# Language model tower: half of the diagonals of B in the recurrence are made by ScalarE instead of GpSimd

**Profile.** The page is one execution under the profiler, slowest core; times in us unless marked ns, Lnnn a source line. Parts: engine busy times, 40 slices in busy tenths (PEclk is TensorE's granted clock), DMA queues, the critical chain, the costliest instruction groups (busy, mean ns, idle before and its releaser), DMA issues.

```text
span 7332.9 us, 118977 instructions
## 1 busy us (share of the span) xinstructions
PE 6326.1 (86%) x39876; PEld 4763.6 (65%) x39877; DVE 5508.8 (75%) x6099; ACT 4539.2 (62%) x8084; POOL 4317.1 (59%) x3001
## 2 busy tenths in 40 slices
PE   6889889889889889889889896796888888888888
PEld 4788788788788788788788785463343343343344
DVE  4888898898898898898888896124666666666666
ACT  5889889888888889889888885231322322322322
POOL 4999999999999999999999996121000000000000
PEclk9999999999999999999999998897888888888888
DMA  1121121111111121111121111312121121121121
GB/s 54 61 71 67 63 71 67 64 69 66 65 67 67 63 71 67 63 71 67 63 71 67 63 68 56 84 37 43 30 43 29 34 43 29 31 46 29 31 42 32
DMA packets 177543, 408.05 MB, mean 56 GB/s; under 512 B 18128, under 2 KB 136528, under 8 KB 144224
## 3 DMA queue, kind: packets, MB, share of 16 engines
q1 hardware_dynamic: 167200, 381.18, 18.0%
q0 software_dynamic: 9792, 20.10, 0.9%
HBM read 350.82 MB, written 50.40 MB: 55 GB/s over the span
## 4 chain that ended last, share of the span: by engine, by line
issue 47%; POOL 41%; PE 8%; DVE 2%; SPq 1%; DMA 1%; ACT 0%; POOLq 0%; DVEq 0%; ACTq 0%
POOL state L729 34%; POOL b_diag L733 5%; PE psW L1718 3%; PE psY L1728 1%; DVE state L1103 1%; PE psC L1718 1%; POOL x_sorted L742 1%; POOL rows_in L714 1%; PE psYT L1528 0%; PE psB L1741 0%; PE psD L1518 0%; SPq L564 0%; PE psD L1519 0%; POOL rstd L685 0%; PE psY L1707 0%
## 5 line engine op out<-in xcount | busy, mean ns | idle before, releaser
L729 POOL TENSOR_TENSOR state<-state,c_ring 128x1024 f32<-128x1024 f32 x1536 | 3654.7, 2390 | 225.0 <-DVE state L1103 217.2
L1103 DVE TENSOR_TENSOR_SCAN state<-decay,psD 128x1024 f32<-128x1024 f32 x1536 | 3425.8, 2273 | 395.2 <-PE psD L1519 306.3
L846 ACT ACTIVATE decay<-dt,a_neg 128x511 f32<-128x511 f32 x3072 | 2041.0, 714 | 556.5 <-DVE state L1103 552.0
L1518 PE MATMUL psD<-ident,dT 128*128 128x128 f32 x9216 | 1594.3, 284 | 268.8 <-DVE state L1103 263.2
L1528 PE MATMUL psYT<-ident,state 128*128 128x128 f32 x12288 | 1645.4, 279 | 88.7 <-POOL state L729 82.4
L856 ACT ACTIVATE dT<-uT,bT 128x384 f32<-128x384 f32 x3072 | 1707.0, 605 | 4.9 <-PE psD L1519 4.9
L1528 PEld LDWEIGHTS psYT<-ident,state 128*128 128x128 f32 x12288 | 1424.7, 144 | 130.1 <-POOL state L729 128.5
L1518 PEld LDWEIGHTS psD<-ident,dT 128*128 128x128 f32 x9216 | 1141.7, 146 | 483.7 <-DVE state L1103 323.8
L685 POOL TENSOR_TENSOR rstd<-vare,neg_half 128x4 f32<-128x4 f32 x33 | 33.2, 1007 | 2198.7 <-DVE vare L1089 2198.7
L1519 PE MATMUL psD<-b_diag,uT 128*128 128x128 f32 x6144 | 1230.5, 283 | 0.0
L1519 PEld LDWEIGHTS psD<-b_diag,uT 128*128 128x128 f32 x6144 | 971.5, 199 | 0.0
(11 more groups left out here) (273 smaller groups left out, 6166.9 us busy)
## 6 DMA issues: line engine op xcount, KB each, us to landing
c_ring<-c_dram SPq DMA_DIRECT2D x256, 1024.0 KB, 4.7
parts_dram<-parts SPq DMA_DIRECT2D x34, 576.0 KB, 3.7
qs<-parts_dram SPq DMA_DIRECT2D x102, 192.0 KB, 6.2
ks<-parts_dram SPq DMA_DIRECT2D x102, 192.0 KB, 12.2
xt_in<-x_sorted SPq DMA_DIRECT2D x72, 96.5 KB, 2.0
h_in<-h_dram SPq DMA_DIRECT2D x17, 384.0 KB, 3.5
y_in<-y_tok SPq DMA_DIRECT2D x17, 384.0 KB, 4.1
w_sb<-w SPq DMA_DIRECT2D x4, 1536.0 KB, 19.8
```

The lines of the kernel that those rows point to most:

```text
L729: pool.tensor_tensor(state[v % STATES][:], state[v % STATES][:], by, ALU.mult).then_inc(weighed.sem, 1)
L846: last = act.activation(decay[v % DECAYS][:, j, 1:T], dt[par][:, m, 1:T], ACT.Exp, scale=a_neg[:, m, n:n + 1])
L1103: dve.tensor_tensor_scan(flat(state[v % STATES]), flat(decay[v % DECAYS]), flat(psD[v % 2]), 0.0, ALU.mult, ALU.add).then_inc(scanned.sem, 1)
L1518: pe.transpose(psD[v % 2][:, j, c * P:(c + 1) * P], dT[n % DRIVES][:, c, m * P:(m + 1) * P], ident[:])
```

**Timings so far.**

- time, median of 3 runs (lowest, highest): 7341.71 us (7337.31, 7347.20)
- the profiled execution: its own time, its span: 7334.72 us, 7332.9 us
- busy: TensorE, VectorE, ScalarE, GpSimd: 6326.1, 5508.8, 4539.2, 4317.1 us
- granted TensorE clock, mean of the profiled execution: 0.916

**Task.**

```python
p = xc @ xproj_w
Bm, Cm = p[..., :d_state], p[..., d_state:2 * d_state]
dt = softplus(p[..., -1:] + dt_bias)
A = -exp(A_log)
def step(h, ins):
    xt, Bt, Ct, dtt = ins
    A_bar = exp(A * dtt[..., None])
    h = A_bar * h + dtt[..., None] * Bt[:, None, :] * xt[..., None]
    y = einsum('bn,bdn->bd', Ct, h)
    return (h, y)
```

**Patch.** GpSimd made the diagonal of all 64 states of a batch. Now it makes those of the 32 even states, and ScalarE makes those of the odd states, with an activation (copy with B as scale) of the identity, in the row of its drives. In three units of the recurrence ScalarE made 2, 2 and 2 pieces of drives; now it makes 2, 3 and 2. The semaphores count accordingly.

```diff
-        driven_a = sig("driven_a", (TC - 1) * NS)
-        diagonal = sig("diagonal", NS)
+        driven_a = sig("driven_a", (2 * TC - 1) * NS // 2)
+        diagonal = sig("diagonal", NS // 2)
...
         def on_pool(n, c):
 
-            return c == TC - 1
+            return c == TC - 1 and n % 2 == 0
+
+        def pieces_upto(n):
+
+            return (2 * TC - 1) * (n // 2) + (TC - 1 if n % 2 == 0 else 2 * TC - 1)
...
                 after(act, drive_ps, b, last_unit(n - DRIVES) + 1)
-                act.activation(dT[n % DRIVES][:, c, :], uT[par][:, c, :], ACT.Copy,
-                               scale=bT[par][:, c, n:n + 1]).then_inc(driven_a.sem, 1)
+                if c < TC - 1:
+                    act.activation(dT[n % DRIVES][:, c, :], uT[par][:, c, :], ACT.Copy,
+                                   scale=bT[par][:, c, n:n + 1]).then_inc(driven_a.sem, 1)
+                else:
+                    act.activation(b_diag[n % DRIVES][:], ident[:], ACT.Copy,
+                                   scale=bT[par][:, c, n:n + 1]).then_inc(driven_a.sem, 1)
...
                 n = (2 * v + 1) // M3
-                after(pe, driven_a, b, (TC - 1) * (n + 1))
-                after(pe, diagonal, b, n + 1)
+                after(pe, driven_a, b, pieces_upto(n))
+                after(pe, diagonal, b, n // 2 + 1)
                 after(pe, scanned, b, v - 1)
```

**Estimate beforehand.** The prediction took four nearly full engines in the recurrence, GpSimd fullest, to bound the kernel. Of 209 us removed from GpSimd, 0.06 us a unit over 1536 units returns, 92 us: 7342 less 92 gives 7250 us, range 7180 to 7325 us.

**Effect.** Change in run time: -1.6%.

| | before | after |
|---|---|---|
| median (lowest, highest), measured together | 7344.45 us (7337.31, 7351.98) | 7223.44 us (7222.34, 7229.92) |
| ratio, 95% interval | 1 | 0.9837 (0.9820 to 0.9854) |
| GpSimd: diagonals, products by C | 414.4, 3654.7 us | 191.8, 3663.9 us |
| GpSimd idle before its products | 225.0 us | 308.7 us |
| ScalarE: diagonals | none | 201.0 us |

The account below looks back on a forecast made before the run.

Parts of the forecast that it names:

- GpSimd is the fullest engine and takes 209 us of diagonals less: In the recurrence, GpSimd, busy 2.74 of 2.88 us a unit, loses 512 of 1024 diagonals at 408 ns each, 209 us.
- ScalarE's new activations take about 385 ns and mostly fill its waits: In the recurrence, 512 activations add 0.128 us a unit to ScalarE, mostly within its 0.38 us of idle time a unit.
- The strongest way to a slower kernel: At ScalarE's bursts of preparation, later decays starve VectorE; a quarter of 197 us lands, about 7390 us; chance of slower 0.11.
- The time of one of the 1536 units: In the recurrence, 2.81 to 2.82 us a unit after the change, GpSimd idling about 0.21; 0.06 us a unit returned.
- TensorE and VectorE keep their work: In the recurrence, the change leaves the work of these two engines as it was, 2.62 and 2.56 us a unit.

**Why the prediction was right, and what it had not seen.**

The time was forecast at 7250 us in a range of 7180 to 7325 and came to 7223 us; 92 us of gain were forecast and 121 measured.

- "GpSimd is the fullest engine and takes 209 us of diagonals less": confirmed. Its diagonals fell from 414.4 to 191.8 us. With GpSimd's half of the diagonals left out and none given to ScalarE, the kernel took 7197.55 us, 144 us less.
- "ScalarE's new activations take about 385 ns and mostly fill its waits": confirmed. They take 392 ns, 201.0 us in all, and ScalarE's idle time ahead of its decays fell from 556.5 to 341.5 us. Added to the kernel before with nothing taken from GpSimd, they cost 26 us (7367.42 against 7341.49 us), an eighth of their length. The strongest way to a slower kernel, that a quarter of them lands on the path with nothing gained (about 49 us), thus exists at half its price, in the stretches of preparation (units 66 to 78 and 90 to 96 of a batch), and was outweighed.
- The time of one of the 1536 units (one scan each) was to stand above the work of the fullest engine, with GpSimd idling 0.21 us of it: measured 0.22, with 2.62 us of work, so 2.834 us a unit where 2.81 to 2.82 was forecast. These were sizes of averages, and averages did not show the main cause.
- "TensorE and VectorE keep their work": this step failed. VectorE had 75 us less busy time, 56 of it in one instruction. Its once-a-batch product of the convolution with its tanh, with both operands in SBUF, needs 1.76 us and took 5.86 us in 15 batches, held behind two products of GpSimd (89.7 us in 16 batches, 33.9 after). After the change GpSimd is 1.4 us further along when that product starts, and it took 2.14 us. The 5.86 was in the trace of the kernel before, in a group of 16 instructions too small for the page.

**The main cause of the measured gain is the end of this hold of VectorE behind GpSimd.** With the kernel before unchanged but for making that product in three parts that read one operand from PSUM (other data, of the same shape), where it isn't held, the time fell from 7341.49 to 7270.07 us, 71 us of the 121. The interval of that run, 0.9888 to 0.9921, makes it 58 to 82 us. The second cause is the lighter GpSimd itself: where the hold can't occur, the change still brought 44 us (7270.07 to 7226.14), and that is net of ScalarE's 26. It shows in the last batch, which has no preparation of a next one: its scans started over 251.3 us without the change and 243.5 us with it, 8 us less, where the batches before it gained 1.6 us each. In those, of a batch's 96 units, 18 to 54 went 3.8 us faster and 66 to 78 and 90 to 96 went 2.2 us slower, which without ScalarE's diagonals is not so (36.9 and 14.8 us, as before). So it was in part luck that the time fell into the range: the forecast put all of its 92 us on the lighter GpSimd, which brought 44, and the rest came from a wait that it did not know.

The hold ends because GpSimd is relieved, and not through ScalarE: the product took 2132 ns with relief alone and 5856 ns with ScalarE's new work alone.

The hold hardly costs through TensorE. With VectorE's gate of z (the instruction behind the held product, for which TensorE waits) put ahead of it, TensorE's wait of 4 us a batch disappeared and the time fell by 5 us only (7334.77 against 7339.37 us). That leaves VectorE's own standing still, 61 us in all and so within the 58 to 82, and the delay that GpSimd gets in turn, 1.5 us a batch. The second was not taken away alone; in the kernel after, one of GpSimd's products is late by 1.5 us a batch, and with the product read from PSUM, where none is late, the time is no shorter (7223.44 and 7226.14 us).

TensorE's clock rose as well: over 4000 us of the recurrence the granted clock was 0.95 before and 0.97 after, a mean between its two levels of 1.2 and 2.4 GHz (1.00 is 2.4). In the kernel before, after TensorE had waited 4.04 us for the gate, four matmuls took 2.93 us at a granted clock of 0.50, the lower level; in the kernel after they took 1.56 us at 1.00. By itself this is worth little: with the gate ahead, the clock was 0.96 and TensorE's busy time 51 us less (6275.6 against 6326.1 us), and the 5 us were all.

What stays open is why VectorE comes in at one break of GpSimd's work and not at another. When VectorE's product started, GpSimd's product for the newest scan was still 1.4 to 1.9 us away in every kernel with the hold, and VectorE came in behind it; in the kernel after and with relief alone it was 0.5 us away, and VectorE came in ahead of it. That distance alone does not decide. With one diagonal put between the two GpSimd products, VectorE's product started 0.80 us into the first, and the diagonal and the second product passed it (7347.34 us, no change). In the kernel before, a tiny instruction of VectorE in the router, also with both operands in SBUF, starts at the same place, 0.8 us into a product with a diagonal and a product behind it, and in 13 of 15 batches it was over with the first product, in 1.61 to 1.66 us. VectorE, then GpSimd:

```profile
2121.28 1.63 DVE L1188 TENSOR_TENSOR chosen_b<-rev,first 128x32 bf16<-128x32 f32 x1
2120.49 2.36 POOL L729 TENSOR_TENSOR state<-state,c_ring 128x1024 f32<-128x1024 f32 x1
2122.84 0.37 POOL L733 TENSOR_SCALAR b_diag<-ident,bT 128x128 f32<-128x128 f32 x1
```

**What to carry to other kernels.**

An engine's total can hide a collision: compare the shortest, median and longest duration of one instruction that runs once per batch, since 1.76/5.85 us tells of a wait that no list of waits names. The shortest, 1.76 us, was that of the first batch, when GpSimd had no product to make. When load is moved between engines, ask what moves in time as well as what moves in amount; here the end of one wait, which came from the shift in GpSimd's position, was worth more (71 us) than the lighter load, net of ScalarE's cost (44 us). To find where in a repeated body the time goes, align it by the starts of one instruction that occurs in every step, then compare stretch by stretch.

**What the runs showed of the hardware.**

- A VectorE instruction with two operands in SBUF (the product of the convolution with its tanh) waited while GpSimd worked on operands in SBUF, and the wait is shown as its own busy time: 5.86 us for 1.76 us of work. It goes the other way too: a diagonal of GpSimd took 1.86 instead of 0.36 us, and a product was late by 1.5 us. VectorE's scans and conv products, with one operand in PSUM, kept 2.27 us and 0.73 to 0.75 us throughout, and the same product with one operand in PSUM took 0.676 us for each 128x512. The Trainium skill, page "SBUF — State Buffer", section "Who interferes with whom", says that "a DVE instruction with two SBUF inputs contends with a GpSimd instruction that reads SBUF", and that issue order decides who blocks. The traces agree with the first; on the second they agree only as far as the instruction that GpSimd had in work when VectorE's was issued.
- The same page's section "Summary: rules for kernel authors" says that the second to issue blocks until the first finishes. Here the measurement says more: VectorE's product, issued 0.44 us into a product of GpSimd, was passed by the next product too, and with one diagonal moved between the two by a diagonal and a product, and waited 4.1 us. A tiny VectorE instruction (128x32) at the same place was not passed and waited 1.4 us.
